# Context normalisation moved out of a stage of its own: statistics in the experts' stages, Pool and TensorE turning rows inside the second attention

## The chip, the cores and the metric

One core of one Trainium2 chip. The metric is device microseconds of one execution of the whole kernel. Before the change: 3812.57 us, median of 3 runs (3809.68 to 3813.65).

## The reference, cut to what matters

`x` is 16 sequences of 56 tokens by 128 channels (896 rows), the context `ctx` is 16 sequences of 1500 rows by 128. Four layers follow each other, each an attention over `x` and the context and a feed-forward part. The change concerns the second attention:

```python
x = layer_norm(x, ln_m_g, ln_m_b)            # the context: 16 x 1500 rows of 128
lat = layer_norm(latents, ln_l_g, ln_l_b)    # the 56 own rows of each sequence
kv_input = jnp.concatenate([x, lat], axis=1) # 1556 rows
q = lat @ Wq
k, v = jnp.split(kv_input @ Wkv, 2, axis=-1)
dots = einsum('bhid,bhjd->bhij', q, k) * scale   # 16 heads
out = einsum('bhij,bhjd->bhid', softmax(dots), v) -> @ Wout
```

The context rows that this layer normalises are the kernel's input and depend on nothing computed before. Row statistics (mean, variance) are over the 128 channels.

## The kernel before, in words

The kernel is written by hand, engine by engine: `program` (L2385 on) runs stages in order, each a block in which every engine has its own instruction list, with semaphores between them; a block ends when all its engines are done. The stages around the change are, in order:

- `layer0_ffn`: two layers, each with norms, a self-attention, a gate and `stage_experts` (L1709). An expert `e` is: up-product (8 matmuls, L1769) into two pairs of PSUM banks, Gelu on ACT (L1821), down-product (32 matmuls, L1779), and a weighted addition to the accumulator on DVE (8 instructions, L1842). TensorE does up(e+1) ahead of down(e). SP loads the weights two experts ahead (L1750, L1752), 256 KB each. The eight experts are a hardware loop of three turns of two experts, and the last two written out behind it (`emit`, L1725). The third use of the stage is in the third layer.
- `stage_context_norm` (L275 to L400), a stage of its own: sixteen batches of 1500 rows. SP loads a batch as 125 partitions x 12 rows (L304, L313), DVE takes statistics (L332, L337), variance, reciprocal and shift (L340 to L346), ACT normalises (L374), TensorE turns 12 tiles of 125x128 (L398), ACT applies gain and bias to the turned copy (L383), Pool to the rows (L356, L359), and SP stores both into DRAM (`ctx1T` L315, `ctx1` L317).
- two norms of `c.x` (`stage_norm`, L118), `stage_own_keys`, which puts the 56 own rows behind the 1500 in `ctx1` and `ctx1T`, and `stage_fold`, which folds the weights into one query matrix per batch in DRAM (`qk`).
- `stage_row_attention` (L403) with `own_keys=True`. The fourth layer's attention uses the same function with `side=...`, and there Pool adds a bias to a mask in every block (L724).

In `stage_row_attention` the order is written out as a table over slots `s`: 32 groups (two per batch, 8 heads each) of 13 slots, one slot per tile of 125 keys. In a slot TensorE turns four blocks of probabilities (L595), makes one or two score chunks of three matmuls each (L583 to L585, two slots plus one group ahead), and applies the tile of two slots earlier (L612 to L614). ACT copies the turned block out of PSUM (`pt_hi`, L683) and takes exponents (L689); DVE makes the low part (`pt_lo`, L750), and adds and takes maxima of the scores (L764). Each fp32 operand is used as a high part plus a low part: a batch's query matrix (L663, L733), its turned context (`ct_hi` L666, `ct_lo` L737, four chunks) and its rows (`cn_hi` L675, `cn_lo` L744, three pieces) are split once per batch. Both forms of the context come from DRAM through one buffer `raw` (`load_t`, `load_n`, L526 to L545). `FIRST` is slot -15, so scores of group 0 fill slots -15 to -2 before the first turned block at slot 0.

Of the kernel before, what the change touches and what calls it, by code (L numbers as in the profile page):

```python
# [17 lines left out]
F32 = mybir.dt.float32  # L18
# [99 lines left out]
def stage_norm(c, src, dst, dst_t=None, affine=None, early=()):  # L118
# [3 lines left out]
    with ExitStack() as st:  # L122
# [6 lines left out]
        gb = sb(f"gb{c.count}", [TP, 2, D]) if affine else None  # L129
        with nc.Block() as block:  # L130
# [13 lines left out]
            def _(dve):  # L144
# [7 lines left out]
                dve.tensor_scalar(var[:], mv[:, :, 1], LN_EPS, None, ALU.add).then_inc(sg["var_ready"], 1)  # L152
                dve.wait_ge(sg["std_ready"], 1)
# [9 lines left out]
                last.then_inc(sg["dst_ready"], 1)  # L163
                if dst_t is not None:
                    dve.wait_ge(sg["transposed"], 1)
                    dve.tensor_copy(two(dst_t[:]), halves(ps[:, 0:2, :])).then_inc(sg["dst_t_ready"], 1)

            @block.scalar
            def _(act):
                act.wait_ge(sg["var_ready"], 1)  # L170
                act.activation(std[:], var[:], ACT.Sqrt).then_inc(sg["std_ready"], 1)

# [102 lines left out]
def stage_context_norm(c):  # L275


    nc, d, sg = c.nc, c.dram, c.stage("ctxnorm")
    ps = c.ps
    NT = SK // KT  # L280
    with ExitStack() as st:
        sb = alloc(c, st)
        raw = sb("cn_raw", [KT, 2, NT, D])
        z = sb("cn_z", [KT, 2, NT, D])
        zt = sb("cn_zt", [D, 2, SK])
        stats = sb("cn_stats", [KT, NT, 6])
        mv = sb("cn_mv", [KT, NT, 2])
        var = sb("cn_var", [KT, NT])
        std = sb("cn_std", [KT, NT])
        rstd = sb("cn_rstd", [KT, NT])  # L290
        shift = sb("cn_shift", [KT, 2, NT])
        scale = sb("cn_scale", [KT, 2, NT])
        gb = sb("cn_gb", [D, 2])
        gbrow = sb("cn_gbrow", [KT, 2, D])
        src = d["ctx"].rearrange("b (t p) d -> b p t d", p=KT)
        dst = d["ctx1"][:, 0:SK, :].rearrange("b (t p) d -> b p t d", p=KT)
        with nc.Block() as block:
            @block.sync
            def _(sp):
                c.clear_old(sp)  # L300
                sp.dma_start(gb[:], d["ln_m_col"]).then_inc(sg["affine"], DMA)
                sp.dma_start(gbrow[:], d["ln_m_row"]).then_inc(sg["affine"], DMA)
                for j in range(2):
                    sp.dma_start(raw[:, j, :, :], src[j]).then_inc(sg[f"raw_loaded_{j}"], DMA)  # L304

                    sp.sem_inc(sg[f"rows_stored_{j}"], DMA)
                    sp.sem_inc(sg[f"zt_stored_{j}"], DMA)

                def pair(i, final):
                    for j in range(2):  # L310
                        if not final:
                            sp.wait_ge(sg["normalised"], i * 2 + (j + 3))
                            sp.dma_start(raw[:, j, :, :], src[i * 2 + (j + 2)]).then_inc(sg[f"raw_loaded_{j}"], DMA)  # L313
                        sp.wait_ge(sg["zt_ready"], i * 8 + 4 * (j + 1))
                        sp.dma_start(d["ctx1T"][i * 2 + j, :, 0:SK], zt[:, j, :]).then_inc(sg[f"zt_stored_{j}"], DMA)  # L315
                        sp.wait_ge(sg["rows_ready"], i * 2 + (j + 1))
                        sp.dma_start(dst[i * 2 + j], z[:, j, :, :]).then_inc(sg[f"rows_stored_{j}"], DMA)  # L317

                with sp.Fori(0, PAIRS - 1) as i:
# [2221 lines left out]
```

## Time and profile before

| | us |
|---|---|
| median of three runs | 3812.57 |
| the profiled execution, its own time | 3823.56 |
| its span (first to last instruction) | 3821.8 |
| TensorE busy in the span | 2947.5 (77%) |
| DVE busy | 2242.2 (59%) |
| ACT busy | 1816.3 (48%) |
| Pool busy | 754.5 (20%) |
| mean granted TensorE clock | 0.864 |

Places in the span, in us from its start: experts of the first layer's two feed-forward layers about 806 to 911 and 1091 to 1211, context norm 1213 to 1484, norms, own keys and fold 1484 to 1571, second attention 1571 to 2375, fourth attention 2757 to 3538. Busy time of an engine counts its instructions from start to end; TensorE's matmuls overlap, so their mean duration is longer than the distance between two of them.

### The profile page before, as it was taken

The numbers are of one execution on the slowest core, as the hardware profiler recorded it, in microseconds if no ns is written. First come the engines' busy times: TensorE is split into PE (matmuls) and PEld (weight loads), VectorE is DVE, ScalarE is ACT, GpSimd is POOL, SyncE is SP. The second block draws the span as 40 slices with busy tenths as digits, with TensorE's granted clock in tenths as the row PEclk, the third lists the DMA queues.
The fourth block names the chain that finished last, engine by engine and source line by source line (L and its number), as shares of the span: only waits on it lengthen the run. The fifth ranks groups of instructions, "written<-read, shape, count | busy, mean of one in ns | idle before, by whom it ended". The sixth has DMA issues, their size and how long they took to land. (4 is left out here: it accounts for less than half of the span.)

```text
span 3821.8 us, 55001 instructions
## 1 busy us (share of the span) xinstructions
PE 2947.5 (77%) x18577; PEld 2332.2 (61%) x18577; DVE 2242.2 (59%) x5943; ACT 1816.3 (48%) x3817; POOL 754.5 (20%) x503
## 2 busy tenths in 40 slices
PE   4888987878876111699999999439589999999366
PEld 1555554556555111499999998317368888888265
DVE  4565564522522442388888887351278888887665
ACT  1444443322323441477777775102267777776036
POOL 1000000200200442000000000000166666664042
PEclk9999998778778555799999999659689999999678
DMA  3434440000001443311111110002421111110066
GB/s 98 97 87 106 100 96 10 1 27 23 1 27 44 144 144 107 120 44 44 44 44 44 44 44 1 17 11 81 133 72 57 57 57 57 57 57 16 16 154 161
DMA packets 178017, 243.42 MB, mean 64 GB/s; under 512 B 16347, under 2 KB 141636, under 8 KB 177260
## 3 DMA queue, kind: packets, MB, share of 16 engines
q1 hardware_dynamic: 169580, 210.79, 19.2%
q0 software_dynamic: 8192, 29.48, 3.1%
q8 instruction: 140, 2.29, 0.3%
q14 instruction: 105, 0.86, 0.1%
HBM read 157.22 MB, written 40.63 MB: 52 GB/s over the span
## 5 line engine op out<-in xcount | busy, mean ns | idle before, releaser
L724 POOL TENSOR_TENSOR sb_p<-sb_side_rows,sb_mask_rows 112x500 f32<-112x500 f32 x384 | 508.5, 1363 | 1527.8 <-DMA sb_mask_rows<-mask 1352.2
L750 DVE TENSOR_TENSOR sb_pt_lo<-ps,sb_pt_hi 125x448 fp32r<-125x448 f32 x800 | 495.9, 620 | 254.7 <-ACT sb_pt_hi L683 254.2
L683 ACT ACTIVATE sb_pt_hi<-ps 125x448 fp32r<-125x448 f32 x800 | 434.5, 543 | 343.7 <-PE ps L595 342.0
L689 ACT ACTIVATE sb_p<-sb_p,sb_less_max 112x500 f32<-112x500 f32 (+1 forms) x768 | 548.3, 714 | 94.0 <-DVE sb_less_max L769 94.0
L595 PEld LDWEIGHTS ps<-sb_ident,sb_p 112*125 112x125 f32 x3200 | 464.4, 189 | 100.9 <-issue 59.5
L595 PE MATMUL ps<-sb_ident,sb_p 112*125 112x112 f32 x3200 | 476.7, 271 | 27.9 <-DVE sb_pt_lo L750 25.7
L583 PE MATMUL ps<-sb_ct_hi,sb_q_hi 128*112 128x500 f32 (+2 forms) x896 | 383.1, 428 | 60.6 <-DVE sb_ct_lo L737 39.0
L1197 DVE TENSOR_REDUCE sb_part_max<-ps 112x1 f32<-112x500 f32 x384 | 244.7, 674 | 201.5 <-PE ps L1060 199.5
L584 PE MATMUL ps<-sb_ct_hi,sb_q_lo 128*112 128x500 f32 (+2 forms) x896 | 326.5, 364 | 0.0
L585 PE MATMUL ps<-sb_ct_lo,sb_q_hi 128*112 128x500 f32 (+2 forms) x896 | 326.1, 364 | 0.0
L1133 ACT ACTIVATE sb_p<-ps 125x896 f32<-125x896 f32 x192 | 176.1, 917 | 264.1 <-PE ps L1035 263.6
L612 PE MATMUL ps<-sb_pt_hi,sb_cn_hi 125*128 125x448 f32 x800 | 297.1, 371 | 0.3 <-DVE sb_pt_lo L750 0.2
L613 PE MATMUL ps<-sb_pt_hi,sb_cn_lo 125*128 125x448 f32 x800 | 293.0, 366 | 0.0
L614 PE MATMUL ps<-sb_pt_lo,sb_cn_hi 125*128 125x448 f32 x800 | 292.3, 365 | 0.0
L764 DVE CUSTOM_DVE_ANT_0 sb_p<-ps,sb_zeros 112x390 f32<-112x390 f32 (+1 forms) x512 | 275.6, 552 | 0.9 <-PE ps L585 0.8
L764 DVE CUSTOM_DVE_ANT_0 sb_p<-ps,sb_p 112x500 f32<-112x500 f32 x384 | 255.6, 666 | 0.8 <-PE ps L585 0.8
L1401 POOL TENSOR_TENSOR sb_k_wide<-sb_k_t,sb_head_of 128x1792 f32<-128x1792 f32 x16 | 52.2, 3265 | 953.2 <-POOLq L1398 858.2
L1060 PE MATMUL ps<-sb_keys,sb_queries 96*112 96x500 f32 x384 | 155.5, 473 | 78.1 <-DMA sb_queries<-sb_wide_low 39.7
L398 PE MATMUL ps<-sb_ident,sb_cn_z 125*128 125x125 f32 x192 | 44.2, 420 | 214.8 <-ACT sb_cn_z L374 214.8
L583 PEld LDWEIGHTS ps<-sb_ct_hi,sb_q_hi 128*112 128x112 f32 x896 | 161.2, 180 | 68.7 <-DVE sb_part_max L764 25.7
L1779 PEld LDWEIGHTS ps<-sb_w,sb_g 128*112 128x112 f32 x1536 | 170.5, 177 | 8.1 <-issue 7.5
L398 PEld LDWEIGHTS ps<-sb_ident,sb_cn_z 125*128 125x128 f32 x192 | 38.0, 225 | 220.8 <-ACT sb_cn_z L374 220.8
(312 smaller groups left out, 5441.6 us busy)
## 6 DMA issues: line engine op xcount, KB each, us to landing
sb_keys<-sb_k_high SPq DMA_DIRECT2D x128, 187.5 KB, 3.8
sb_raw<-ctx SPq DMA_DIRECT2D x32, 750.0 KB
qk<-sb_qk_a SPq DMA_DIRECT2D x8, 1792.0 KB, 6.6
sb_q_lo<-qk SPq DMA_DIRECT2D x32, 448.0 KB, 3.3
sb_raw<-ctx1T SPq DMA_DIRECT2D x16, 778.0 KB, 5.8
sb_w<-f_w SPq DMA_DIRECT2D x48, 256.0 KB, 2.9
sb_ct<-ctxT SPq DMA_DIRECT2D x16, 750.0 KB, 4.5
sb_keys<-sb_k_low SPq DMA_DIRECT2D x64, 187.5 KB, 4.0
```

The costliest lines, as they stand in the source:

```text
L583: pe.matmul(out, q_hi[j][:, rows], ct_hi[j][:, k0:k0 + kn], start=True, stop=False)
L584: pe.matmul(out, q_lo[j][:, rows], ct_hi[j][:, k0:k0 + kn], start=False, stop=False)
L585: pe.matmul(out, q_hi[j][:, rows], ct_lo[j][:, k0:k0 + kn], start=False, stop=True).then_inc(sg["scored"], 1)
L595: last = pe.transpose(ps[0:KT, TURN_BANK + s % 2, r * TP:(r + 1) * TP], p[slot_of(g, r)][:, k * KT:(k + 1) * KT], c.ident[0:TP, 0:TP])
L612: pe.matmul(out, cn_hi[j][:, k, :], pt_hi[b][:], start=(k == 0), stop=False)
L613: pe.matmul(out, cn_lo[j][:, k, :], pt_hi[b][:], start=False, stop=False)
L614: pe.matmul(out, cn_hi[j][:, k, :], pt_lo[b][:], start=False, stop=(k == NT - 1)).then_inc(sg["applied"], 1)
L683: act.activation(pt_hi[b][:], ps[0:KT, TURN_BANK + s % 2, 0:QW], ACT.Copy).then_inc(sg["pt_high"], 1)
L689: act.activation(p[u][:, k0:k1], p[u][:, k0:k1], ACT.Exp, bias=less_max[:, u:u + 1], accum_out=part_sum[:, g % 2, r, j:j + 1]).then_inc(sg ...
L724: pool.tensor_tensor(p[slot_of(g, r)][:, k0:k1], side_rows[:, hp, k0:k1], mask_rows[:, k0:k1], ALU.add).then_inc(sg["biased"], 1)
L750: dve.tensor_tensor(pt_lo[b][:], ps[0:KT, TURN_BANK + s % 2, 0:QW], pt_hi[b][:].bitcast(F32), ALU.subtract).then_inc(sg["pt_low"], 1)
L764: dve.tensor_tensor_reduce(p[u][:, k0:k0 + kn], ps[0:TP, SCORE_BANK + q % SCORE_BANKS, 0:kn], added, scale, -3.0e38, ALU.add, ALU.max, par ...
```

## The change

- `stage_context_norm` is gone. `ctx1` and `ctx1T` keep only the own rows.
- `stage_experts` gets `stats_of`. In the two feed-forward layers of the first layer, expert `e` of layer `l` also loads batch `8*l + e` of the context on SP (750 KB, behind the weights of expert e+2, two buffers) and DVE runs 12 `bn_stats` and 12 `bn_aggr` on it before it waits for the down-product. Means and variances stay in SBUF.
- `emit` writes all eight experts out; the hardware loop is gone, for all three uses of the stage.
- the first of the two norms before the attention also turns the variances of all 192 row tiles into reciprocals of the standard deviation.
- in the second attention SP loads only context rows, two buffers, and small own parts. Pool normalises them in place, four instructions over 125x512 for each four tiles (12 per batch). TensorE turns four tiles (`turn_rows`), three times per batch, into bank 7 (for batch 0 into banks 3 to 5, all before the first score). ACT and DVE split the turned context out of PSUM in chunks of 500, and the rows out of the same buffer.

```diff
+def own_split(n):            # slots at which batch n is split: q, three chunks, own columns
+            if n == 0: return [FIRST] * (NC + 1)
+            if n == 1: return [-5, -4, -1, 2, 3]
+            g0 = (2 * n - 3) * NT
+            return [g0, g0 + 1, g0 + 3, g0 + 11, g0 + 12]
...
+                def load_own(n):
+                    j = n % 2
+                    if n >= 2:
+                        sp.wait_ge(sg["n_low"], NP * (n - 1))
+                        sp.wait_ge(sg["t_low"], (NC + 1) * (n - 1))
+                    sp.dma_start(rows_in[j][:, 0:SK // KT, :],
+                                 ctx_rows[n].rearrange("(t p) d -> p t d", p=KT)).then_inc(sg[f"rows_loaded_{j}"], DMA)
+                    sp.dma_start(rows_in[j][0:S, NT - 1, :], own_rows1[n]).then_inc(sg[f"own_loaded_{j}"], DMA)
+                    sp.dma_start(own_cols[j][:], own_cols1[n]).then_inc(sg[f"own_loaded_{j}"], DMA)
+                    if n >= 2:
+                        sp.wait_ge(sg["scored"], chunk_no(2 * n - 2, 0, 0))
+                    sp.dma_start(q_lo[j][:].bitcast(F32), d["qk"][n]).then_inc(sg[f"own_loaded_{j}"], DMA)
...
+                def turn_rows(n, m):
+                    pe.wait_ge(sg["normed"], TURNS * n + m)
+                    if n:
+                        if m > 1 or n == 1:
+                            pe.wait_ge(sg["t_low"], (NC + 1) * n + m)
+                        if n > 1:
+                            pe.wait_ge(sg["scaled_ready"], 2 * n - 3 + (1 if m == TURNS else 0))
+                    bank = turned_bank(n, m)
+                    for k in range(4):
+                        last = pe.transpose(ps[:, bank, k * KT:(k + 1) * KT], rows_of(n)[:, 4 * (m - 1) + k, :],
+                                            c.ident[0:KT, 0:KT])
+                    last.then_inc(sg["rows_turned"], 1)
...
+                if own_keys:
+                    for m in range(1, TURNS + 1):
+                        turn_rows(0, m)
                 for s in range(FIRST, LAST_SLOT):
...
+                    if own_keys:
+                        for x in turns_at(s):
+                            turn_rows(*x)
...
+                @block.gpsimd
+                def _(pool):
+                    for n in range(B):
+                        pool.wait_ge(sg[f"rows_loaded_{n % 2}"], DMA * (n // 2 + 1))
+                        for m in range(TURNS):
...
+                            link(pool.tensor_tensor(rows, rows, mean, ALU.subtract))
+                            link(pool.tensor_tensor(rows, rows, rstd, ALU.mult))
+                            link(pool.tensor_tensor(rows, rows, gb[:, 0:1, :].to_broadcast([KT, 4, D]), ALU.mult))
+                            pool.tensor_tensor(rows, rows, gb[:, 1:2, :].to_broadcast([KT, 4, D]), ALU.add).then_inc(
+                                sg["normed"], 1)
...
         def emit(run, before, step):
             before()
-            with run.Fori(0, E // 2 - 1) as i:
-                for j in range(2):
-                    step(i, j, True, True)
-            for j in range(2):
-                step(E // 2 - 1, j, False, j == 0)
+            for e in range(E):
+                step(e // 2, e % 2, e < E - 2, e < E - 1)
...
+                        if stats_of is not None:
+                            e = i * 2 + j
+                            sp.wait_ge(sg["stats"], e + 1)
+                            sp.dma_start(context[j][:], d["ctx"][stats_of + e + 2].rearrange(
+                                "(t p) d -> p t d", p=KT)).then_inc(sg[f"context_{j}"], DMA)
...
+                def context_stats(e):
+                    dve.wait_ge(sg[f"context_{e % 2}"], (e // 2 + 1) * DMA)
...
+                    for t in range(SK // KT):
+                        last = dve.bn_stats(stats[:, t, :], context[e % 2][:, t, :])
...
+                    for t in range(SK // KT):
+                        last = dve.bn_aggr(c.context_mv[:, stats_of + e, t, :], stats[:, t, :])
```

How it moves instructions, at two places. First ACT in the experts' stage of the second feed-forward layer (`ACT_TABLE_LOAD` loads ACT's function table). Before, the loop's body begins with a load:

```order
335 L1821 ISA
336 L1821 ACT_TABLE_LOAD
337 L1821 ACTIVATE sb_g<-ps,sb_b 128x896
338 L1818 REGISTER_ALU
```

and further down the branch back, with the two experts behind the loop:

```order
360 L1728 REGISTER_ALU
361 L1728 COMPARE_AND_BRANCH
362 L1821 ACTIVATE sb_g<-ps,sb_b 128x896 x8
363 L1734 UNCONDITIONAL_BRANCH
364 L362 UNCONDITIONAL_BRANCH
```

After the change the same stage on ACT is

```order
302 L1823 UNCONDITIONAL_BRANCH
303 L1835 ACT_TABLE_LOAD
304 L1835 ACTIVATE sb_g<-ps,sb_b 128x896 x32
305 L1739 UNCONDITIONAL_BRANCH
306 L177 UNCONDITIONAL_BRANCH
```

The load that stood in the body, and ran in each of the loop's three turns, now stands once ahead of all 32 Gelus.

Second, TensorE in the second attention, at the first four turned tiles of the fourth batch, in the steady part (L536 is what L595 was, L524 to L526 what L583 to L585 were, L553 to L555 what L612 to L614 were):

```order
1502 L553 MATMUL ps<-sb_pt_hi,sb_cn_hi 128x448
1503 L554 MATMUL ps<-sb_pt_hi,sb_cn_lo 128x448
1504 L555 MATMUL ps<-sb_pt_lo,sb_cn_hi 128x448
1505 L567 MATMUL ps<-sb_ident,sb_rows_in 128x125 x4
1506 L536 MATMUL ps<-sb_ident,sb_p 125x112 x4
1507 L524 MATMUL ps<-sb_ct_hi,sb_q_hi 112x390
1508 L525 MATMUL ps<-sb_ct_hi,sb_q_lo 112x390
1509 L526 MATMUL ps<-sb_ct_lo,sb_q_hi 112x390
```

The four matmuls of L567 stand between two slots; everything else in these slots is as before. There are 48 such fours, three of them ahead of the first score.

## Rows read from the trace of the kernel before

**Rows 1.** Busy by stretch: length, PE, PEld, DVE, ACT, POOL, clock, DMA share, GB/s
```profile
1213.00:1480.00 267.00, 44.20 (x192) 37.97 (x192) 107.17 (x432) 116.20 (x273) 109.52 (x32) 0.50 0.42 137
1910.00:2010.00 100.00, 98.55 (x614) 91.58 (x613) 81.27 (x234) 73.07 (x173) 0.00 (x0) 1.00 0.14 42
2900.00:3000.00 100.00, 95.85 (x553) 82.04 (x552) 82.66 (x201) 72.21 (x174) 64.29 (x49) 1.00 0.17 54
```

**Rows 2.** Timeline at both ends of context norm: start, length, instruction, idle before
```profile
1211.47 1.22 DVE L1859 TENSOR_TENSOR sb_x<-sb_x,sb_r 112x1024 f32<-112x1024 f32 x1 [0.33 <-PEq L1734]
...
1474.95 0.26 SPq L317 DMA_DIRECT2D ctx<-sb_cn_z  x1
1484.06 1.64 DVE L147 BATCH_NORM_STATS2 sb_stats<-sb_x 112x6 f32<-112x128 f32 x8 [25.04 <-PEq L297]
```

**Rows 3.** Waits inside context norm: us in total, times, longest
```profile
DVE sb_cn_stats L332 <- DMA sb_cn_raw<-ctx: 129.8, 16, 11.3
```

**Rows 4.** Groups by line, DVE: the reciprocal nearest in size
```profile
L1225 DVE RECIPROCAL sb_inverse<-sb_us 128x224 f32<-128x224 f32 x16 | 24.7, 1544 | 18.3 <-ACT sb_us L1155 18.3
```

**Rows 5.** Timeline, experts of the second feed-forward layer, DVE and ACT
```profile
1121.74 2.16 DVE L1842 SCALAR_TENSOR_TENSOR sb_r<-ps,sb_cw,sb_r 112x128 f32<-112x128 f32 x8 [22.42 <-PE ps L1779]
1135.88 2.16 DVE L1842 SCALAR_TENSOR_TENSOR sb_r<-ps,sb_cw,sb_r 112x128 f32<-112x128 f32 x8 [11.97 <-PE ps L1779]
1148.95 2.16 DVE L1842 SCALAR_TENSOR_TENSOR sb_r<-ps,sb_cw,sb_r 112x128 f32<-112x128 f32 x8 [10.91 <-PE ps L1779]
...
1123.09 1.28 ACT L1821 ACT_TABLE_LOAD   x1 [7.46 <-PE ps L1769]
```

**Rows 6.** Loads: two context batches issued together and their first readers; weights
```profile
1213.78 7.02 SPq L304 DMA_DIRECT2D sb_cn_raw<-ctx  x2
1223.96 2.42 DVE L332 BATCH_NORM_STATS2 sb_cn_stats<-sb_cn_raw 125x6 f32<-125x128 f32 x12 [11.27 <-DMA sb_cn_raw<-ctx]
...
1231.36 2.42 DVE L332 BATCH_NORM_STATS2 sb_cn_stats<-sb_cn_raw 125x6 f32<-125x128 f32 x12 [1.67 <-DMA sb_cn_raw<-ctx]
...
sb_w<-f_w SPq DMA_DIRECT2D x16, 256.0 KB, 2.8
```

**Rows 7.** Timeline, start of the second attention
```profile
1574.12 0.33 SPq L532 DMA_DIRECT2D sb_q_lo<-qk  x1
...
1583.50 0.56 DVE L764 CUSTOM_DVE_ANT_0 sb_p<-ps,sb_zeros 112x390 f32<-112x390 f32 x1
...
1594.21 0.69 DVE L744 TENSOR_TENSOR sb_cn_lo<-sb_raw,sb_cn_hi 125x512 fp32r<-125x512 f32 x1 [4.31 <-ACT sb_cn_hi L675]
...
1604.02 1.09 DVE L733 TENSOR_TENSOR sb_q_lo<-sb_q_lo,sb_q_hi 128x896 fp32r<-128x896 f32 x1 [5.15 <-ACT sb_q_hi L663]
...
1607.72 1.08 PE L595 MATMUL ps<-sb_ident,sb_p 112*125 112x112 f32 x4
```

**Rows 8.** Timeline: turns of two neighbouring slots, the next work, and context norm's twelve
```profile
1900.10 0.59 PE L595 MATMUL ps<-sb_ident,sb_p 112*125 112x112 f32 x4
...
1900.46 0.41 PE L583 MATMUL ps<-sb_ct_hi,sb_q_hi 128*112 128x390 f32 x1
...
1234.58 2.76 PE L398 MATMUL ps<-sb_ident,sb_cn_z 125*128 125x125 f32 x12 [25.64 <-ACT sb_cn_z L374]
```

**Rows 9.** Pool's instructions: context norm's, the fourth attention's, self-attention's (min/median/max)
```profile
L356 POOL TENSOR_TENSOR sb_cn_z<-sb_cn_z,sb_cn_gbrow x16: 3419/3424/3427, 1237.4 to 1468.0; 125x1536 f32<-125x1536 f32 x16
L724 POOL TENSOR_TENSOR sb_p<-sb_side_rows,sb_mask_rows x384: 1233/1272/2134, 2758.0 to 3509.9; 112x500 f32<-112x500 f32 x192
L1401 POOL TENSOR_TENSOR sb_k_wide<-sb_k_t,sb_head_of x16: 3178/3186/3883, 676.9 to 1031.1; 128x1792 f32<-128x1792 f32 x16
```

**Rows 10.** DVE beside Pool: context norm's shift; `cn_lo` in the second, then the fourth attention
```profile
L346 DVE SCALAR_TENSOR_TENSOR sb_cn_shift<-sb_cn_mv,sb_cn_scale x16: 171/2956/2960, 1229.5 to 1456.1; 125x12 f32<-125x12 f32 x16
L744 DVE TENSOR_TENSOR sb_cn_lo<-sb_raw,sb_cn_hi 125x512 fp32r<-125x512 f32 x32 | 22.2, 692 | 6.1 <-ACT sb_cn_hi L675 4.3
L744 DVE TENSOR_TENSOR sb_cn_lo<-sb_raw,sb_cn_hi 125x512 fp32r<-125x512 f32 x48 | 39.1, 815 | 4.8 <-ACT sb_cn_hi L675 4.8
```

More of the change, by code:

```diff
@@ L477, in split_t_at, with rows_read_by @@
                 yield n, s - at
+    def rows_read_by(s):
+        done = [(NC + 1) * n + m + 1 for n in range(B) for m in range(1, TURNS + 1) if own_split(n)[m] - 1 < s]
+        return max(done)
     def split_n_at(s):
@@ L493, in stage_row_attention @@
         cn_lo = [sb(f"cn_lo{j}", [KT, NT, D], F32R) for j in range(2)]
-        raw = sb("raw", [D, NT * D])
+        if own_keys:
+            rows_in = [sb(f"rows_in{j}", [KT, NT, D]) for j in range(2)]
+            own_cols = [sb(f"own_cols{j}", [D, S]) for j in range(2)]
+            gb = sb("gb", [KT, 2, D])
+        else:
+            raw = sb("raw", [D, NT * D])
         p = [sb(f"p{u}", [TP, NKP]) for u in range(P_SLOTS)]
@@ L709, in _ @@
                         copy_scaled(g)
+            if own_keys:
+                @block.gpsimd
+                def _(pool):
+                    link = Link(pool, sg["pool_chain"])
+                    pool.wait_ge(sg["affine"], DMA)
+                    for n in range(B):
+                        pool.wait_ge(sg[f"rows_loaded_{n % 2}"], DMA * (n // 2 + 1))
+                        for m in range(TURNS):
+                            tiles = slice(4 * m, 4 * m + 4)
+                            rows = rows_of(n)[:, tiles, :]
+                            mean = c.context_mv[:, n, tiles, 0:1].to_broadcast([KT, 4, D])
+                            rstd = c.context_rstd[:, n, tiles].unsqueeze(2).to_broadcast([KT, 4, D])
+                            link(pool.tensor_tensor(rows, rows, mean, ALU.subtract))
[3 more added lines that the diff above has]
+                                sg["normed"], 1)
             if side:
@@ L805, in _ @@
                 if own_keys:
-                    dve.memset(raw[:], 0.0)
+                    for j in range(2):
+                        dve.memset(rows_in[j][:, NT - 1, :], 0.0)
                     for u in range(P_SLOTS):
@@ L1722, in stage_experts @@
             cw_t = sb("cw_t", [E, PAIRS, TP])
+        if stats_of is not None:
+            context = [sb(f"context{j}", [KT, SK // KT, D]) for j in range(2)]
+            stats = sb("stats", [KT, SK // KT, 6])
         UP, DOWN = 0, 4
@@ L1745, in before @@
                         sp.dma_start(w2s[j][:], w2[:, j, :, :]).then_inc(sg[f"w2_{j}"], DMA)
+                    if stats_of is not None:
+                        for e in range(2):
+                            sp.dma_start(context[e][:], d["ctx"][stats_of + e].rearrange("(t p) d -> p t d", p=KT)).then_inc(
+                                sg[f"context_{e}"], DMA)
                 def step(i, j, two_more, one_more):
```

226 lines of the change are left out of this document (93 added, 133 removed).

## The prediction

> **What bounds the kernel now.** I read the busy time by stretch first, since the shares of the whole span mix stages with different limits. In the stage of context norm no engine is busy for half of the 267 us: TensorE 44, DVE 107, ACT 116, Pool 110, at a granted clock of 0.50, while the DMA engines move 137 GB/s [rows 1]. It is a chain, batch by batch, and the list of waits names its main link: DVE waits 130 us for the loads of the context [rows 3]. Every microsecond of this stage stands in the span, since nothing else runs there. The second attention is the opposite: TensorE 98.5 of 100 us busy at full clock, DVE 81, ACT 73, Pool 0 [rows 1]. So what the change takes away was pure span, and what it adds lies in three places: beside the experts, ahead of the second attention's first score, and on the one engine that paces that attention's loop.
>
> I then read the timeline at the borders of the stage [rows 2], at the experts [rows 5], at the start of the attention [rows 7] and inside one slot of it [rows 8], because the terms come from there.
>
> **Term 1, the stage.** The last addition before it ends at 1211.47 + 1.22 = 1212.69. A norm that follows a stage directly starts 0.33 us after the instruction before it; that is the idle time in front of the addition itself, which stands at such a border. The norm in question starts at 1484.06 [rows 2]. Gone: 1484.06 - 1212.69 - 0.33 = **-271.0 us**. It takes with it the end of the stage, where from the last issue of a store at 1474.95 until 1484.06 only a DMA was under way.
>
> **Term 2, the norm.** It gets a variance addition, a square root and a reciprocal over 192 columns. Only the reciprocal is long: 1.544 us for 224 columns [rows 4], so 1.3 for 192, and it stands at the end of that DVE list. The addition delays DVE by some 0.3, the root runs on ACT in the shadow. **+1.6** (bounds 0.5 and 2.5).
>
> **Term 3, the experts.** TensorE and ACT pace this stage, one expert per 13.07 us (1135.88 to 1148.95), DVE idle for 10.9 of it [rows 5]. The new statistics are 12 + 12 instructions, 2.42 us for the twelve `bn_stats` [rows 6] and less than half of that for the aggregation. With the 2.16 of weighted addition that is about 5.7 of 13.07 on DVE, so DVE costs nothing: the cover is TensorE's own work on the expert, and it stands ten microseconds wide. The loads are the narrower question. SP now puts the context of expert e+2 between the second weights of e+2 and the first of e+3. Two context batches issued together have their first readers at 1223.96 and 1231.36, so one occupies the queue for 7.4 us; a weight block lands 2.8 us after its issue [rows 6]. In sequence: 2.8 for the first block, 7.4, and about 1 more for the next block's own data (2.8 less the latency that the first has already paid) make 11.2, against 13.07 to the up-product that wants it. It fits by under 2 us, and I take **0**; the case where it does not is a rival.
>
> The written-out loop takes something away. The interval between two weighted additions is 14.14 us where a table load falls into it (1121.74 to 1135.88, with the load at 1123.09) and 13.07 where none does [rows 5]. The load runs once per turn of the hardware loop. The first cannot be avoided, the second and third of each feed-forward layer go: 2 x 2 x 1.07 = **-4.3**. In the third use of the stage the intervals show no such difference, so nothing there. That the loop's register work goes too I count as 0 (a gain of 1 or 2 at best).
>
> **Term 4, ahead of the first score.** Before, SP issues the first load at 1574.12 and DVE takes the first maximum at 1583.50 [rows 7]. Now TensorE turns all twelve tiles of batch 0 before it scores, and each four wait for Pool. The rows land 10.2 us after issue (1213.78 to 1223.96) [rows 6]. Pool has no instruction of this size in the trace. From below, a third of context norm's 1536 columns gives 3.42 / 3 = 1.14 us; from above, the fourth attention's 500 columns take 1.27 in the median [rows 9]. I take 1.3 with the gap between chained instructions, since the size is nearest to the second: 12 x 1.3 = 15.6. So the third four is ready at 1574.1 + 10.2 + 15.6 = 1599.9. Turning takes 0.9 at the low clock (2.76 for twelve) [rows 8], ACT and DVE split it in 1.3 more: first maximum at about 1602, 18.5 later than before. But part comes back at once. Before, from the first maximum to the first turned block at 1607.72 there are 24.2 us, in which DVE idles 4.31 and 5.15 because the rows, and then the second batch's columns, come through the one buffer [rows 7]. Both are in SBUF by then now. 24.2 - 9.5 = 14.7, plus about 1 for meeting Pool: first turn at 1618 instead of 1608. **+10** (bounds 5, with Pool at 1.14 and no meeting, and 20, if none of the idle time vanishes).
>
> **Term 5, the turned tiles.** 45 fours stand in the loop of an engine that is 98.5% busy, so their time is added whole. The distance from the four turns of a slot to the next work is 1900.46 - 1900.10 = 0.36; from first start to last end they are 0.59 [rows 8]. Context norm turned the same shape at 2.76 / 12 = 0.23 each at clock 0.50, so 0.115 at 1.00, 0.46 for four. I take that, since it is the same instruction: 45 x 0.46 = **+20.7** (bounds 16 and 27).
>
> **Term 6, lateness in the loop.** Pool is now active there, 12 instructions per batch, 16 of about 48 us (1607.7 to the loop's end at 2375, sixteen batches). Where Pool is active for 64 of 100 us, in the fourth attention, TensorE is 95.9 busy instead of 98.5 [rows 1], and `cn_lo` grows from 0.69 to 0.82 us [rows 10]. Half as much Pool activity, on half the operations, is a quarter to a half of those 2.7%, of 767 us: 5 to 10. From below it is 0, since most of Pool's work falls in slots in which DVE has no split. ACT now also waits for turned rows at the head of three slots per batch, with two slots of slack before TensorE misses the result. I take **+4** (bounds 0 and 21).
>
> What this rests on is a lock, and the trace shows it: `cn_shift`, 12 columns, takes 0.17 us alone and 2.96 while Pool works on a 3.42 us instruction [rows 9, 10]. The Trainium skill, SBUF — State Buffer, section "Who interferes with whom", says that only the port pair of DVE and GpSimd collides, that a DVE instruction with two SBUF inputs contends for it with GpSimd's reads, and that the loser waits for the whole instruction. By that rule each of the batch's five such splits could wait 1.3 us, 16 x 5 x 1.3 = 104 us of DVE time. The rows would hide that too: DVE is idle for 19% of the loop, about 145 us, so term 6 stays where it is, and only a run of such waits in one slot would show.
>
> **The sum.** -271.0 + 1.6 - 4.3 + 10 + 20.7 + 4 = **-239.0**. Against the profiled execution, whose own time is 3823.56 (span 3821.8), that is 3584.6. This execution stands 11 us above the median of the runs shown, 3812.57, from which I predict **3573.6 us**. With the bounds of the terms: the forecast by itself runs from 3563 to 3592.
>
> **The rivals.**
> *The weights come late.* Nothing may overlap in the queue: 10.2 for a context batch from issue, plus 2.8 and 2.8, is 15.8 per expert against 13.07. Six experts of each layer have such a load in front of them: 12 x 2.7 = 33. 3606 us. For it speaks that context rows are many small packets; against it that the two batches landed 7.4 apart, not 10.2.
> *The loop catches the fourth attention's lateness and more.* The whole 2.7% (21) where I count 4, and ACT's waits for the query matrix, which is split two slots earlier than before while its load is issued no earlier: up to 1 us in 15 batches. 17 + 15 on top: 3606 us. Speaks for it: in the fourth attention it is measured. Against: Pool is active for a third of the time, not two thirds.
> *Less is exposed.* Term 4 at 5, term 5 at 16, term 6 at 0 and the loop's register work gone: 3558.
> *Slower than before.* Pool's chain of 12 becomes longer than a batch and paces the attention. It costs nothing up to about 49 us per batch, 4.1 per instruction. To eat the whole gain it must add 239 us over 15 batches, 16 each: 65 us, 5.4 per instruction, four times what the rows show. Two operands are spread along the innermost axis, which might be dear on Pool; but self-attention's instruction has one such operand too and takes 3.19 for 1792 columns [rows 9]. At 5.6 the time would be 3820 or more.
> The Trainium skill, GPSIMD Engine Reference, section "Engine selection", says for a two-input elementwise operation to use the vector engine, GPSIMD being about twice as slow. By that rule terms 4 and 6 would be smaller on DVE, but Pool's own rate is already in the rows that I used, and the sum stays the same.
>
> **How the numbers follow.** Forecast 0.66; weights late 0.13; late loop 0.12; less exposed 0.07; slower 0.02. The likeliest gives the time. The range must leave out no more than 0.2: 3556 to 3602 holds the forecast, the gain case and the partial forms of both late cases. A measurement of this kernel can tell about 0.2% (8 us) from no change; every case but one is 200 us away from that. Faster 0.97, same 0.01, slower 0.02.
>
> **What would show it.** Right: no instruction between the addition and the norm; experts' additions 13.07 apart throughout, with one table load per stage; first maximum of the second attention some 28 us after SP's first load, Pool's instructions at 1.2 to 1.4 us; TensorE still above 95% busy in the loop and the loop 20 to 30 us longer. Wrong: up-products that wait for a DMA, Pool instructions above 2 us, TensorE waiting for turned rows or for `seen` in the slots of the splits, or a first score later than 35 us after the load.

## The result, and the profile after

| | us |
|---|---|
| before, median of four runs | 3811.12 (3808.79 to 3813.65) |
| after, median of four runs | 3552.15 (3548.40 to 3560.89) |
| ratio | 0.9324, 95% interval 0.9305 to 0.9342 |
| forecast | 3573.6, range 3556 to 3602 |
| the profiled execution after, its own time (span) | 3551.83 (3550.0) |

The gain is 259 us where 239 were forecast, and the time lies 4 us below the range. The table places it. Each part is the distance between two marks, that is, between the starts of two instructions, in the profiled spans. A second profile of the kernel before (span 3808.7 instead of 3821.8, run `e1_before_again`) gives the same within 1 us for every part, so the parts can be trusted more closely than the two spans:

| part, from mark to mark | before | second profile of before | after | change | forecast |
|---|---|---|---|---|---|
| start of the addition to the norm behind it | 272.59 | 272.86 | 1.54 | -271.1 | -271.0 |
| that norm to the next | 5.50 | 5.49 | 6.76 | +1.3 | +1.6 |
| experts' stages, norm to the end, both | 295.50 | 296.45 | 290.45 | -5.0 | -4.3 |
| memset of `spread` to slot 0 of the second attention | 34.20 | 33.64 | 48.20 | +14.0 | +10 |
| slot 0 to the last addition of `y` | 774.90 | 774.46 | 771.53 | -3.4 | +24.7 |
| sum | | | | -264.2 | -239.0 |

The memset of `spread` is one of DVE's first instructions of the attention, slot 0 is TensorE's first turned block, and the last addition of `y` is DVE's last addition of the attention's output to `x`. The rest is -7.6 against the first profile of before and +5.7 against the second, small amounts spread over stages that the change leaves alone.

The timeline on DVE at the border where the stage was (as [rows 2]; start, length, instruction, idle before):

```profile
1202.53 1.23 DVE L1887 TENSOR_TENSOR sb_x<-sb_x,sb_r 112x1024 f32<-112x1024 f32 x1 [0.33 <-PEq L1739]
1204.07 1.64 DVE L150 BATCH_NORM_STATS2 sb_stats<-sb_x 112x6 f32<-112x128 f32 x8 [0.32 <-PEq L1880]
...
1209.17 1.34 DVE L172 RECIPROCAL sb_context_rstd<-sb_c_std 125x192 f32<-125x192 f32 x1
1210.83 0.29 DVE L150 BATCH_NORM_STATS2 sb_stats<-sb_z_a 112x6 f32<-112x128 f32 x1 [0.32 <-PEq L133]
```

The norm follows the addition with 0.32 us of idle time. The reciprocal over 192 columns takes 1.34.

The experts of the second feed-forward layer on DVE, then SP's queue in the same stretch (as [rows 5, 6]):

```profile
1115.04 2.16 DVE L1870 SCALAR_TENSOR_TENSOR sb_r<-ps,sb_cw,sb_r 112x128 f32<-112x128 f32 x8 [12.26 <-PE ps L1793]
1117.12 2.41 DVE L1857 BATCH_NORM_STATS2 sb_stats<-sb_context 125x6 f32<-125x128 f32 x12
1119.56 0.90 DVE L1861 BATCH_NORM_AGGREGATE sb_context_mv<-sb_stats 125x2 f32<-125x6 f32 x12
1128.04 2.16 DVE L1870 SCALAR_TENSOR_TENSOR sb_r<-ps,sb_cw,sb_r 112x128 f32<-112x128 f32 x8 [7.58 <-PE ps L1793]
...
1141.05 2.16 DVE L1870 SCALAR_TENSOR_TENSOR sb_r<-ps,sb_cw,sb_r 112x128 f32<-112x128 f32 x8 [7.58 <-PE ps L1793]
```

```profile
1128.41 0.33 SPq L1765 DMA_DIRECT2D sb_context<-ctx  x1
1128.79 7.23 SPq L1759 DMA_DIRECT2D sb_w<-f_w  x1
```

The additions are 13.00 apart, and DVE still idles 7.58 between them. The weights' issue behind a context load takes 7.23 us, and nothing waits for it.

The start of the second attention after (as [rows 7]): SP, Pool, TensorE, then DVE.

```profile
1292.53 0.29 SPq L479 DMA_DIRECT2D sb_rows_in<-ctx  x1
...
1302.57 1.04 POOL L702 TENSOR_TENSOR sb_rows_in<-sb_rows_in,sb_context_mv 125x512 f32<-125x512 f32 x1 [273.22 <-DMA sb_rows_in<-ctx]
...
1316.47 1.26 POOL L705 TENSOR_TENSOR sb_rows_in<-sb_rows_in,sb_gb 125x512 f32<-125x512 f32 x1
...
1317.78 1.10 PE L567 MATMUL ps<-sb_ident,sb_rows_in 125*128 125x125 f32 x4 [3.70 <-POOL sb_rows_in L705]
...
1321.20 0.55 DVE L768 CUSTOM_DVE_ANT_0 sb_p<-ps,sb_zeros 112x390 f32<-112x390 f32 x1
...
1327.69 1.30 DVE L748 TENSOR_TENSOR sb_cn_lo<-sb_rows_in,sb_cn_hi 125x512 fp32r<-125x512 f32 x1 [1.13 <-ACT sb_cn_hi L654]
...
1330.06 1.72 DVE L748 TENSOR_TENSOR sb_cn_lo<-sb_rows_in,sb_cn_hi 125x512 fp32r<-125x512 f32 x1
...
1332.19 1.41 DVE L748 TENSOR_TENSOR sb_cn_lo<-sb_rows_in,sb_cn_hi 125x640 fp32r<-125x640 f32 x1
```

The rows land 10.0 us after issue, Pool needs 15.2 for twelve instructions, and the first maximum comes 28.67 after SP's first load of context rows ("SP's first load" below).

The loop, busy by stretch, 760 us of each kernel: the kernel before (a longer stretch than in [rows 1]), then after; length, PE, PEld, DVE, ACT, POOL, clock, DMA share, GB/s.

```profile
1610.00:2370.00 760.00, 748.80 (x4658) 696.39 (x4656) 614.75 (x1769) 552.56 (x1302) 0.00 (x0) 1.00 0.13 40
```

```profile
1345.00:2105.00 760.00, 759.50 (x4843) 716.46 (x4842) 617.30 (x1768) 552.72 (x1303) 192.50 (x166) 1.00 0.08 24
```

In the same 760 us TensorE runs 4843 matmuls instead of 4658, at the same clock of 1.00. That is 185 more. The fours in this stretch are 42, or 168 matmuls; the other 17 are work that came sooner. The whole loop, from slot 0 to the last addition of `y`, has 4916 matmuls instead of 4744, 172 more, in 3.4 us less. These 172 are 43 fours: of the 45 that the prediction put into the loop, the first two of the second batch stand at 1334.74 and 1339.18, ahead of slot 0 at 1340.13. So the loop took 43 fours in and grew no longer. What made the room stands in the slots. The median distance between the starts of two slots' turns (L595 before, L536 after), over groups 4 to 27, worked out from the timelines of TensorE (us; a batch is an even and an odd group):

```
slot                   0    1    2    3    4    5    6    7    8    9   10   11   12   group
even groups, both    1.57 1.57 2.10 1.57 1.57 1.68 2.11 2.33 1.58 1.57 1.58 2.11 1.57   22.9
odd, before          1.57 1.58 2.10 1.57 1.76 1.96 2.17 3.23 1.58 1.58 1.57 2.10 1.58   24.3
odd, after           1.99 1.58 2.53 1.57 1.58 1.68 2.10 2.34 1.57 1.57 1.99 2.12 1.56   24.2
```

(In every fourth group slot 3 takes 5.06 instead of 1.57, with the projection.) The fours stand in slots 0, 2 and 10 of the odd groups, 0.42 each. But slots 4 to 7 lost 0.19 + 0.28 + 0.07 + 0.90 = 1.44 us before, and lose nothing after. Slot 7 of one odd group, TensorE and DVE, before:

```profile
1790.32 0.36 PE L614 MATMUL ps<-sb_pt_lo,sb_cn_hi 125*128 125x448 f32 x1
1791.32 1.02 PE L628 MATMUL ps<-sb_spread,sb_minus 128*128 128x448 f32 x2 [0.63 <-DVE sb_spread L784]
1792.17 0.59 PE L595 MATMUL ps<-sb_ident,sb_p 112*125 112x112 f32 x4
```

```profile
1780.53 1.09 DVE L733 TENSOR_TENSOR sb_q_lo<-sb_q_lo,sb_q_hi 128x896 fp32r<-128x896 f32 x1 [0.43 <-ACT sb_q_hi L663]
...
1787.02 0.56 DVE L737 TENSOR_TENSOR sb_ct_lo<-sb_raw,sb_ct_hi 128x388 fp32r<-128x388 f32 x1
...
1788.50 0.56 DVE L737 TENSOR_TENSOR sb_ct_lo<-sb_raw,sb_ct_hi 128x388 fp32r<-128x388 f32 x1
...
1790.66 0.60 DVE L784 TENSOR_TENSOR sb_spread<-ps,sb_select 4x448 f32<-4x448 f32 x1
```

and the same place after, TensorE, then DVE:

```profile
1521.86 0.36 PE L555 MATMUL ps<-sb_pt_lo,sb_cn_hi 125*128 125x448 f32 x1
1522.06 0.92 PE L585 MATMUL ps<-sb_spread,sb_minus 128*128 128x448 f32 x2
1522.81 0.59 PE L536 MATMUL ps<-sb_ident,sb_p 112*125 112x112 f32 x4
```

```profile
1521.29 0.60 DVE L788 TENSOR_TENSOR sb_spread<-ps,sb_select 4x448 f32<-4x448 f32 x1
```

Before, a batch's five splits stand in slots 2 to 6, one per slot. From the first of them at 1780.53 on, no row of DVE shows idle time up to the tile `spread` at 1790.66, so it reaches that tile late; TensorE's spread of the inverses starts 1.00 after the start of the last matmul instead of 0.20. After, DVE has idle time in these slots, and `spread` is begun 0.77 before TensorE uses it. The list of waits in the loop before names the line, and the row is missing after (us in total, times, longest):

```profile
PE ps L628 <- DVE sb_spread L784: 9.1, 15, 0.7
```

### The profile page after: what moved, and what is told of

It is laid out like the page before. It is cut to its first block and busy times, and to the rows that moved or that the text cites. A ratio compares the mean times of both kernels' runs of the same rounds, so it can differ in the third digit from the quotient of the medians.

```text
span 3550.0 us, 53914 instructions
## 1 busy us (share of the span) xinstructions
PE 2923.4 (82%) x18577; PEld 2324.0 (65%) x18577; DVE 2192.5 (62%) x5898; ACT 1693.6 (48%) x3540; POOL 867.4 (24%) x663
## 3 DMA queue, kind: packets, MB, share of 16 engines
q1 hardware_dynamic: 143052, 173.92, 17.5%
## 5 line engine op out<-in xcount | busy, mean ns | idle before, releaser
L536 PEld LDWEIGHTS ps<-sb_ident,sb_p 112*125 112x125 f32 x3200 | 461.8, 189 | 90.5 <-issue 48.4
L536 PE MATMUL ps<-sb_ident,sb_p 112*125 112x112 f32 x3200 | 474.4, 271 | 27.1 <-DVE sb_pt_lo L754 26.0
L524 PE MATMUL ps<-sb_ct_hi,sb_q_hi 128*112 128x500 f32 (+2 forms) x896 | 382.9, 427 | 32.1 <-DVE sb_ct_lo L741 18.8
L526 PE MATMUL ps<-sb_ct_lo,sb_q_hi 128*112 128x500 f32 (+2 forms) x896 | 325.5, 363 | 0.0
L553 PE MATMUL ps<-sb_pt_hi,sb_cn_hi 125*128 125x448 f32 x800 | 297.2, 372 | 0.3 <-DVE sb_pt_lo L754 0.3
L555 PE MATMUL ps<-sb_pt_lo,sb_cn_hi 125*128 125x448 f32 x800 | 292.6, 366 | 0.0
L702 POOL TENSOR_TENSOR sb_rows_in<-sb_rows_in,sb_context_mv 125x512 f32<-125x512 f32 x48 | 50.1, 1045 | 706.2 <-DMA sb_rows_in<-ctx 706.2
L524 PEld LDWEIGHTS ps<-sb_ct_hi,sb_q_hi 128*112 128x112 f32 x896 | 161.1, 180 | 39.0 <-issue 21.6
L526 PEld LDWEIGHTS ps<-sb_ct_lo,sb_q_hi 128*112 128x112 f32 x896 | 158.3, 177 | 21.9
```

Source lines behind the costliest of these rows:

```text
L524: pe.matmul(out, q_hi[j][:, rows], ct_hi[j][:, k0:k0 + kn], start=True, stop=False)
L526: pe.matmul(out, q_hi[j][:, rows], ct_lo[j][:, k0:k0 + kn], start=False, stop=True).then_inc(sg["scored"], 1)
L536: last = pe.transpose(ps[0:KT, TURN_BANK + s % 2, r * TP:(r + 1) * TP], p[slot_of(g, r)][:, k * KT:(k + 1) * KT], c.ident[0:TP, 0:TP])
L553: pe.matmul(out, cn_hi[j][:, k, :], pt_hi[b][:], start=(k == 0), stop=False)
L555: pe.matmul(out, cn_hi[j][:, k, :], pt_lo[b][:], start=False, stop=(k == NT - 1)).then_inc(sg["applied"], 1)
```

## The experiments

Marks and slot distances below are read as in the tables above. "Attention" is the stretch from the memset of `spread` to the last addition of `y`: 809.10 and 808.10 in the two profiles before, 819.73 after. It repeats less closely than these two suggest: in `e3_experts_written_out`, which leaves it as it was, it takes 811.61 (its loop 776.03).

**The kernel before once more** (`e1_before_again`), because its profiled execution lay 11 us above the median.

> A second profile of the kernel before, since the profiled execution on which the prediction rests was 11 us slower than the median. Theory A (the slowness of that execution lay in the context norm's stage, which is paced by loads): its span is near 3811 and the distance between the addition's end and the norm's first instruction is some 260 us instead of 271. Theory B (it is spread over the whole program): the distance is 271 again, and the missing microseconds are elsewhere.

Its time is 3810.52, span 3808.7. The context norm's distance is 272.86 instead of 272.59, so the 11 us were no part of the stage, and no other part of the table holds more than 1 of them. They are spread over the program.

**Splits moved, in the kernel before** (`e2_spread_splits`):

```diff
+            elif n >= 2 and own_keys:
+                g0 = (2 * n - 3) * NT
+                for m, slot in enumerate([g0 + 1, g0 + 2, g0 + 9, g0 + 10, g0 + 11]):
+                    if slot == s:
+                        yield n, m
```

> The kernel before with one table entry changed: in the second attention the five splits of a batch's query matrix and columns stand in slots 1, 2, 9, 10, 11 of the odd group instead of 2, 3, 4, 5, 6, from the third batch on. Theory A (before, the splits crowded DVE in slots 2 to 6, so that the spread of slot 7 came late and TensorE lost 1.44 us per batch; the change moved them and so paid for its own turned tiles): 14 batches x 1.44 = 20 us less, about 3791, and TensorE's slot 7 of an odd group goes from 3.2 to 2.3 us. Theory B (TensorE lost this time to something else in these slots, such as the loads that run there): no change within 3 us. The output is the reference's.

3806.92 us, ratio 0.9988 (0.9975 to 1.0), attention 802.44: some 6 us instead of 20. Slot 7 of the odd groups is cured (2.33), but slots 2 to 5 are late by 0.4, 0.1, 0.3 and 0.1, and there is a new wait in the loop:

```profile
ACT sb_q_hi L668 <- DMA sb_raw<-ctx1T: 15.4, 14, 1.8
```

One semaphore counts the load of the query matrix and that of the turned context, and in slot 1 the latter has not landed. The mechanism is there, but the run cannot price it.

**The same, behind the load** (`e5_spread_splits_later`), with `[g0 + 2, g0 + 3, g0 + 9, g0 + 10, g0 + 11]`.

> The kernel before, with one table changed: in the second attention the five splits of a batch's query matrix and columns (ACT high part, DVE low part), from the third batch on, stand in slots 2, 3, 9, 10 and 11 of the odd group instead of 2 to 6. In the run with slots 1, 2, 9, 10, 11 slot 7 was cured (3.23 to 2.33 us) but slots 2 to 5 lost 0.6 to the load of the turned context that had not landed. Theory A, the crowd of splits in slots 3 to 6 stretched slots 4 to 7 by 1.44 us per batch and nothing else did: an odd group goes from 24.3 us to 22.9 to 23.1, and the stretch from the memset at the attention's start to the last addition shortens by 14 x 1.2 to 1.4 = 17 to 20 us against the kernel before (808 to 809), that is to about 790; the whole time falls by 0.45 to 0.5%. Theory B, the single buffer for both forms of the context is the cause, and moving splits only moves the wait: the odd group stays at 23.7 or more, 9 us or less in all.

3799.44 us, ratio 0.9964 (0.9951 to 0.9977), attention 792.48, 15.6 to 16.6 less. The odd group takes 23.15 instead of 24.35: 1.2 x 14 = 16.8. The wait of L633 (L628 before) for `spread` falls from 9.1 us to

```profile
PE ps L633 <- DVE sb_spread L789: 0.2, 1, 0.2
```

Slots 4 and 5 keep 0.25 between them. In the changed kernel, which splits the query matrix in slot 0, that is gone too; no run moves that split alone.

**Splits put back, in the changed kernel** (`e6_splits_added_in_crowd`). DVE's side, ACT's is alike:

```diff
+    def again_at(s):
...
+                if s == g0 + 4 + m:
+                    yield n, m
...
+                    dve.tensor_tensor(copy_lo[x % 2][:], ct_hi[n % 2][:, 0:500].bitcast(F32),
+                                      copy_hi[x % 2][:].bitcast(F32), ALU.subtract).then_inc(sg["again_low"], 1)
```

> The changed kernel, with work added and nothing else: from the third batch on, in slots 4, 5 and 6 of the odd group, ACT copies 500 columns of the turned context to a spare tile and DVE subtracts it into another, so that each of these slots has one more split, as the kernel before had there. TensorE's list is unchanged, and nobody waits for the spare tiles. Theory A, a slot pays for splits on DVE because TensorE's spread of the inverses in slot 7 waits for DVE: slots 5 to 7 grow by 0.8 to 1.5 us per batch, the attention by 14 x that = 11 to 21 us, the whole time to about 3563 to 3573. Theory B, DVE's 19 to 26% of idle time takes them in, and the gain of the changed loop has another cause (one buffer less shared, loads by rows): the slots stay within 0.1 us and the time at 3552, within 5.

3569.88 us, 17.7 above the changed kernel's median, ratio to before 0.9366 (0.935 to 0.9383). Attention 836.68, +17.0. TensorE's list is the same, yet slot 7 of the 14 odd groups takes 3.07 to 3.68, 3.44 in the median, instead of 2.33:

```profile
1528.42 1.02 PE L595 MATMUL ps<-sb_spread,sb_minus 128*128 128x448 f32 x2 [0.81 <-DVE sb_spread L817]
```

DVE's 19% of idle time did not absorb three instructions of 0.77 us per batch, since it was idle in other slots. Slot 7 accounts for 15.6 of the 17 us; most of the rest is slot 5, which is late by 0.3 to 0.5 in three groups.

**The spread one slot later, in the kernel before** (`e10_spread_one_slot_later`), the splits where they were:

```diff
-                    if 0 <= g < GROUPS and k == 7:
+                    if 0 <= g < GROUPS and k == 8:
                         spread_inverse(g)
...
-                    if 0 <= g < GROUPS and k == 8:
+                    if 0 <= g < GROUPS and k == 9:
                         copy_scaled(g)
```

> The kernel before, its splits where they were (slots 2 to 6 of the odd group), with one other thing moved: in both row attentions TensorE's spread of the inverses stands in slot 8 instead of 7, and ACT's copy of it in slot 9 instead of 8. Theory A, what the crowd costs in slot 7 (3.23 us against 2.33) is TensorE's wait for DVE's tile `spread`, which DVE reaches late behind the splits: with a slot more DVE has caught up, and slots 7 and 8 together lose 0.7 to 0.9 us per odd group; the attention shortens by 10 to 14 us, the whole time by about 0.3%. Theory B, DVE is simply behind and TensorE waits for its low parts instead: under 3 us.

Slots 7 and 8 take 1.58 + 2.33 instead of 3.23 + 1.58, 0.90 less, and the attention is 795.12, 13 to 14 less; slots 4 to 6 keep what they lost. The whole gains more than I expected: 3788.55, ratio 0.9928 (0.991 to 0.9947). The fourth attention uses the same function, and its stretch falls from 790.8 to 779.8. There DVE and Pool share the work, and this row of the fourth attention before is gone:

```profile
PE ps L628 <- DVE sb_spread L784: 5.4, 14, 0.4
```

**The fours twice, in the changed kernel** (`e4_rows_turned_twice`):

```diff
-                    for k in range(4):
+                    for k in [k for _ in range(2 if n else 1) for k in range(4)]:
```

> The changed kernel with every four of turned tiles after batch 0 issued twice into the same bank. Theory A (a four costs TensorE its whole distance of 0.42 us, since the loop is paced by it): 45 x 0.42 = 19 us more, about 3571. Theory B (there is slack in the loop and the fours are partly hidden, which is why the loop did not grow): under 8 us more.

3566.78 us, attention 838.01, +18.3, which is 45 x 0.41: 17.5 of it in the loop, from its 43 fours, and 0.8 ahead of slot 0, from the other two. A four costs its whole time. So the loop did not hide them; something else was taken away.

**Half of Pool's work, in the changed kernel** (`e8_pool_half_chain`). It leaves out gain and bias of the context rows:

```diff
-                            link(pool.tensor_tensor(rows, rows, rstd, ALU.mult))
-                            link(pool.tensor_tensor(rows, rows, gb[:, 0:1, :].to_broadcast([KT, 4, D]), ALU.mult))
-                            pool.tensor_tensor(rows, rows, gb[:, 1:2, :].to_broadcast([KT, 4, D]), ALU.add).then_inc(
+                            pool.tensor_tensor(rows, rows, rstd, ALU.mult).then_inc(
```

> The changed kernel without gain and bias on the context rows: Pool has two instructions per four tiles instead of four, and the output is not the reference's. Theory A, the start is paced by Pool's chain, and the loop isn't: the first maximum comes 3 x 2 x 1.28 = 7.7 us sooner after SP's first load (21 instead of 28.7), the loop from first turned block to last addition stays within 3 us of 771.5, since Pool is far ahead there. Theory B, Pool's port also costs the loop: cn_lo falls back from 0.77 to 0.69 us on DVE, and the loop becomes 5 to 10 us shorter.

One execution, 3532.46 us, with the attention at 809.27. The first maximum stands 20.7 us after SP's first load, 7.9 sooner. The loop takes 770.93 against 771.53, and 770.90 in `e9_context_loaded_twice`, which has all of Pool's work there: half of Pool's work costs the loop nothing that can be measured. At the start the three `cn_lo` fall back,

```profile
1318.87 0.69 DVE L746 TENSOR_TENSOR sb_cn_lo<-sb_rows_in,sb_cn_hi 125x512 fp32r<-125x512 f32 x1 [1.15 <-ACT sb_cn_hi L654]
1320.63 0.68 DVE L746 TENSOR_TENSOR sb_cn_lo<-sb_rows_in,sb_cn_hi 125x512 fp32r<-125x512 f32 x1
```

and the way from first maximum to slot 0 is 17.02 instead of 18.93.

**The experts written out, in the kernel before** (`e3_experts_written_out`): the last line of `emit` as in the change, nothing else.

> The kernel before with only emit written out, for all three uses of the experts' stage. Theory A (the repeated table loads are what the written-out form saves): 4 x 1.07 = 4.3 us less, up to 6 with the register work, about 3806. Theory B (in the changed kernel the experts' gain came from somewhere else): no change.

3811.49 us, ratio 1.0 (0.9985 to 1.0015). A time of 3800 with executions 20 us apart cannot show 4. The trace can: the two stages take 144.96 and 145.71, together 290.67, against 295.50 and 296.45 before and 290.45 after the change. So the changed experts owe all of their 5 us to the loop, and context loads and statistics cost nothing. (The first of the two stages ends at 926 in the kernel before, not at 911 as written above.)

**Each later context batch loaded twice, in the changed kernel** (`e9_context_loaded_twice`):

```diff
+                            sp.dma_start(spare[j][:], d["ctx"][stats_of + e + 2].rearrange(
+                                "(t p) d -> p t d", p=KT)).then_inc(sg[f"spare_{j}"], DMA)
```

> The changed kernel, with each context batch that SP loads behind an expert's weights loaded twice, the first time into a spare tile. Theory A, the working of the experts' term: a batch takes 7.4 us of the queue, so the weights behind two of them land 2.8 + 14.8 + 1 = 18.6 us after the issue of the first weight block, 5.6 more than an expert's 13.0; up-products wait for the DMA, and the additions stand 13 to 19 us apart in each expert with a doubled load, up to 12 of them: +30 to +65 us in the two stages, 3580 to 3615. Theory B, the weights wait for the issue on SP's queue alone, which takes about 7 us each time and holds back nothing that is due: the two loads overlap, additions stay 13.0 apart and the time within 5 us of 3552.

3609.39 us, +57, each stage some 30 longer. In the first stage's additions, from 852.83 to 925.64, four experts take 72.81, 18.2 each in the mean where 2.8 + 14.8 + 1 = 18.6 was worked out. They are not even: 22.5, 13.8, 23.3 and 13.3, so the sum is right and the picture of one wait per expert is not. TensorE waits for weights, here in the second stage up to 1215:

```profile
PE ps L1786 <- DMA sb_w<-f_w: 14.7, 3, 7.3
```

The queue's arithmetic holds in the mean, and so does its margin: a second batch of 7.4 us adds 5.2, which leaves one batch some 2 us to spare.

**The first batch one stage early** (`e7_first_batch_early`). In `stage_fold` SP loads batch 0 and Pool runs its twelve instructions, in a buffer that outlives the stage:

```diff
+                sp.dma_start(c.first_rows[:, 0:SK // KT, :],
+                                  d["ctx"][0].rearrange("(t p) d -> p t d", p=KT)).then_inc(sg["first_rows"], DMA)
...
-                    for n in range(B):
+                    pool.sem_inc(sg["normed"], TURNS)
+                    for n in range(1, B):
```

> The changed kernel, with the first batch's rows of the second attention loaded and normalised by Pool one stage earlier, beside the folding of the weights, in a buffer that outlives the stage; Pool starts the attention with the second batch. Theory A, the start of the changed attention is the chain of a 10 us load and twelve Pool instructions: the first maximum comes 7 to 10 us after SP's first load instead of 28.7, and the fold stage (81 us between the norm before it and the attention's memset) doesn't grow, since Pool and SP's queue have room there; 17 to 20 us less, about 3534. Theory B, the batch is then ready but TensorE's start is bounded by the query matrix and own rows, or the fold stage grows by Pool's 15 us: the saving is under 8 us, 3545 or more.

3533.84 us, ratio 0.9278 (0.9261 to 0.9295), 18 less than the changed kernel. The first maximum stands 8.5 us after SP's first load, slot 0 30.50 behind the memset instead of 48.20, and the fold stage's stretch doesn't grow (1212.12 to 1293.23 is 81.11, and 1210.83 to 1291.93 was 81.10).

**Both kernels beaten** (`e11_early_and_late_spread`): the early first batch and the later spread in the changed kernel.

> The changed kernel with two additions: the first batch normalised one stage early (3533.8 us by itself), and the spread of the inverses one slot later in both row attentions (slot 8, its copy in slot 9). In the kernel before the later spread gave 13.5 us in the second attention and 11.0 in the fourth. Theory A, the changed second attention has no wait left in slot 7, so nothing is gained there, and the fourth attention, which the change doesn't touch, gains its 11 us: 3523, and the stretch of the fourth attention 780 instead of 791. Theory B, the two gains are of one kind, and a later spread also shortens the changed second attention by 5 us or more: below 3518.

3523.11 us, ratio 0.9223 (0.92 to 0.9247). The second attention takes 800.80 (801.06 with the early batch alone), so the later spread gives it nothing, and the fourth takes 780.9 instead of 790.7. The wait that the change had removed cannot be removed again, and where it was left it still could be.

## Why the prediction was right, and where it was wrong

**Term 1** was exact: 271.05 against 271.0. This stage, in which nothing else ran, was worth its distance between two neighbours.

**Term 2** came out at 1.3 of 1.6, **term 3** at 5.0 of 4.3. One table load per stage, additions 13.00 apart, no up-product that waits for a DMA. The rival "weights late" was wrong for the reason given against it, and the doubled load shows that it was near.

**Term 4** was +14.0 for +10. Its first half was right, 28.67 us for 28. Pool's instructions are of two kinds, 1.04 and 1.28 us, and with gaps the mean was 1.26 where 1.3 was taken. The second half was short by 3.2: 18.93 from first maximum to slot 0 where 14.7 + 1 was worked out. Of these 1.9 go with half of Pool's work, when `cn_lo` takes 0.69 instead of 1.30 to 1.72. That is the lock of [rows 10] at the one place where Pool is busy without pause and DVE has three splits in a row; I had counted it in the loop, with 1 us for "meeting Pool" here. The Trainium skill, SBUF — State Buffer, section "Who interferes with whom", says of a DVE instruction with two SBUF inputs that it contends with GpSimd's reads; the trace agrees, 0.69 against 1.72 us for the same tile shape. Of the remaining 1.3, about 0.8 are the two fours that stand ahead of slot 0: with each doubled, the same stretch takes 19.78 instead of 18.93. They belong to term 5. The last 0.5 I did not take apart.

**Terms 5 and 6 are the steps that failed**: +24.7 forecast, -3.4 measured. The price of term 5 was right, 0.42 for 0.46 a four, 18.9 in all, and the doubled fours paid it again; its count was 43 in the loop and two ahead of it. Term 6 was 4 and is about 0: with half of Pool's work gone the loop doesn't change beyond its own spread. What is missing is a term of the other sign. The change's table of split slots was read for when its operands are needed and not for what the old slots had cost. In [rows 1] stands 98.55 busy of 100, and I read it as an engine without room, where added time is added whole. It had 1.44 us of waiting per odd group, 14 groups, 20.2 us, all in slots 4 to 7. In these 14 groups stand 42 fours: 42 x 0.42 - 20.2 = -2.6. Measured, the odd groups are 3.3 shorter together and all other groups unchanged (0.03). The 0.8 between is in the first profile of before, where three odd groups are longer than the median by 0.2 to 0.6; the second profile has one such group, and the loop is 2.9 shorter than its. Three runs show it from three sides: the splits moved alone give some 16, DVE's work put back costs 17, and the wait moved out of the way gives some 13.5 with the splits in place.

Why the busy share hid it: in those 760 us before, 11.2 are idle, about half of the 20. In the slot above 0.80 us is lost ahead of the spread, of which 0.63 is shown as idle, and the row of L628 itself is 1.02 long instead of 0.92. The missing 0.17 is the tail of the matmul before: its row is 0.36 long, while the next starts 0.20 after it when nothing waits, so about 0.16 of any wait behind it counts as busy. The small waits of slots 4 to 6 vanish for the most part in the same way. The Trainium skill, Perfetto Trace Analysis, section "Identifying the Most-Contended Engine", warns that matmul busy share is no good measure of how near TensorE is to its peak, and names the busy share of weight loads as one to use instead. The trace agrees: that went from 696.39 to 716.46 of 760 where the matmuls' went from 748.80 to 759.50.

**The rivals.** "Less is exposed" gave 3558 and was nearest, and that was luck in the main: term 6 was 0 as it says, but term 4 was 14 where it has 5, and term 5 was paid in full. "The loop catches the fourth attention's lateness" had the right row and the wrong direction: a part of that attention's lateness is the same wait for `spread`. And the range was too narrow on the low side because no case in it made the loop shorter, which the named wait of 9.1 us would have given.

## What to carry to other kernels

When a change moves work on an engine that is not the bottleneck, ask not only whether the new places have room but what waits ended at the old ones; a list of waits by line and a table of distances by slot show it, busy shares don't. "Already 98% busy" is a bound on nothing until slots with and without the suspected work have been compared. And an engine's idle share helps only if it is idle before its due time: DVE had 19% and three instructions of 0.77 us per batch cost 1.2 us each batch.

## What the runs showed that I had not expected

- Pool's instruction over 125x512 takes 1.04 us when its second operand is one number per row (mean, rstd, spread along the innermost axis) and 1.28 when it is a row of 128 (gain, bias). The prediction had feared the first kind as the dear one.
- A DMA issue on SP right behind a 750 KB load of 512-byte rows takes 5.6 to 8.5 us by itself in nearly every place after the change (1.3 to 1.4 behind the second context load of each experts' stage); [rows 6] had shown two such loads as one row of 7.02.
- Executions of one kernel lie up to 20 us apart (3802 to 3824), while the two experts' stages together repeat within 1.5 us and the second attention within 3.5 (808.10, 809.10 and 811.61 in three profiles of it before; 819.73 and 819.48 in two of it after). Effects of 4 to 6 us were out of reach of 12 timed runs and plain in a trace.
